# Decoder layers on eight cores: queries and keys projected ahead of values, fewer warm-up matmuls, constants and wide zeros moved

**Profiler page.** How to read it: one execution, slowest core, us unless ns; L and a number is a source line. 1 busy time by engine, 2 the same in 40 slices (tenths; PEclk the granted TensorE clock), 3 DMA queues, 4 the chain that set the end, 5 groups by cost and what they waited for, 6 DMA issues and landing times.

```text
span 203.6 us, 4364 instructions; the slowest of 8 cores (198.8 to 203.6 us)
## 1 busy us (share of the span) xinstructions
PE 180.2 (89%) x1700; PEld 120.8 (59%) x1702; DVE 142.4 (70%) x353; ACT 89.5 (44%) x183; POOL 86.1 (42%) x113
## 2 busy tenths in 40 slices
PE   7998976688994978999988779999999999999991
PEld 5396653445742556657865234445545668889991
DVE  7868555559789477887568765889888686726163
ACT  3047972424600373855353568866675700010000
POOL 8997322599253001000025059787778750000002
PEclk9999999999998799999999579999999999999997
DMA  4899996000000000000000000000000000000000
GB/s 92 229 216 292 354 306 243 3 2 3 3 0 0 0 3 2 0 0 3 3 3 0 0 0 3 0 0 2 5 0 0 3 0 0 3 0 0 0 3 26
DMA packets 2038, 9.17 MB, mean 45 GB/s; under 512 B 353, under 2 KB 866, under 8 KB 1762
## 3 DMA queue, kind: packets, MB, share of 16 engines
q1 hardware_dynamic: 2018, 8.89, 15.3%
HBM read 8.76 MB, written 0.13 MB: 44 GB/s over the span
## 4 chain that ended last, share of the span: by engine, by line
PE 73%; DVE 14%; ACT 6%; issue 3%; POOL 2%; POOLq 0%; DVEq 0%
PE PS L1021 7%; PE PS L905 6%; PE PS L420 4%; PE PS L895 4%; PE PS L505 4%; PE PS L465 3%; PE PS L896 3%; PE PS L609 3%; PE PS L1038 3%; PE PS L921 2%; DVE NMP L1565 2%; PE PS L514 2%; PE PS L877 2%; PE PS L436 2%; DVE NMW L1975 2%
## 5 line engine op out<-in xcount | busy, mean ns | idle before, releaser
L1347 POOL TENSOR_TENSOR SM<-SM,powm 128x1 f32<-128x1 f32 (+2 forms) x12 | 7.3, 611 | 57.7 <-DVE SM L1506 57.6
L1975 DVE TENSOR_REDUCE NMW<-PS 128x1 f16<-128x512 f32 x32 | 20.7, 687 | 7.0 <-PE PS L877 6.5
L1286 ACT ACTIVATE AREA<-PS,LN_LIFT 128x512 f32<-128x512 f32 x32 | 20.3, 684 | 7.3 <-PE PS L896 4.3
L1066 ACT ACTIVATE AREA<-PS,LN_LIFT 128x512 f32<-128x512 f32 (+1 forms) x24 | 14.5, 631 | 19.8 <-PE PS L469 12.6
L1473 POOL TENSOR_TENSOR VP<-VP,AREA 128x512 f32<-128x512 f32 x16 | 20.4, 1272 | 6.6 <-ACT AREA L1286 5.9
L1565 DVE TENSOR_REDUCE NMP<-PS 128x4 f16<-128x512 f32 (+2 forms) x24 | 14.4, 626 | 4.7 <-PE PS L437 4.6
L905 PE MATMUL PS<-AREA,VX 128*64 128x256 f32 x128 | 15.5, 385 | 0.0
L420 PE MATMUL PS<-identb 128*128 128x128 bf16 x196 | 14.5, 233 | 0.6 <-ACT AREA L1066 0.6
L1988 DVE RECIPROCAL V<-PS 128x256 f32<-128x256 f32 x8 | 14.1, 1758 | 1.1 <-PE PS L914 0.8
L895 PE MATMUL PS<-AREA,KHL 128*128 128x512 f16 x32 | 13.3, 416 | 1.7 <-ACT AREA L1279 1.5
L420 PEld LDWEIGHTS PS<-identb 128*128 128x128 bf16 x196 | 13.4, 106 | 1.6 <-ACT AREA L1066 0.8
(11 more groups left out here) (319 smaller groups left out, 423.3 us busy)
## 6 DMA issues: line engine op xcount, KB each, us to landing
W<-in_w SPq DMA_DIRECT2D x1, 3460.0 KB, 29.1
W<-in_w SPq DMA_DIRECT2D x1, 1888.0 KB, 18.4
AREA<-in_convrows SPq DMA_DIRECT2D x1, 768.0 KB, 12.0
AREA<-in_w SPq DMA_DIRECT2D x1, 512.0 KB, 7.8
R<-in_rows SPq DMA_DIRECT2D x1, 512.0 KB, 9.9
W<-in_w SPq DMA_DIRECT2D x1, 416.0 KB, 13.2
W<-in_w SPq DMA_DIRECT2D x1, 259.0 KB, 6.6
W<-in_w SPq DMA_DIRECT2D x1, 256.0 KB, 4.3
```

Source lines behind the costliest of these rows:

```text
L1066: f(PN[:, n % RING, 0:HG * nq], bank(4 + n % 2, 0, HG * nq), func, scale=scale, bias=bias).then_inc(*did("p"))
L1286: f(PX[:, c % 2, kt, :], bank(3 + (NK * c + kt) % 2), ACT.Exp, scale=float(XD) ** -0.5, bias=LN_LIFT[:]).then_inc(*did("px"))
L1975: v.tensor_reduce(NMW[:, c, m:m + 1], bank(1 + n % 2 if n else 3), AX.X, ALU.max, negate=True).then_inc(*did("xmax"))
```

**Old kernel.**

- median of 3 runs: 205.59 us (204.86 to 206.17)
- profiled execution: its own time: 205.29 us
- its span (slowest core, core 2): 203.6 us; the eight cores 198.8 to 203.6 us
- busy: PE, DVE, ACT, POOL: 89%, 70%, 44%, 42%
- share of the chain that ended last: PE, DVE, ACT, POOL: 73%, 14%, 6%, 2%
- granted TensorE clock, core 2: 0 to 60 us, 64 to 70 us, 100 to 204 us: 1.00, 0.72, 0.95
- GpSimd idle after the fourth causal mask (22.35 to 24.84 us): 2.49 us
- ScalarE's squares of the second tile (L1110, at 15.26 us): 0.39 us
- the VectorE operation L1760 (128x128 f32, in and out of SBUF, as L1766): 0.28 us

**Computes.**

```python
def _L0_attn_ref(x, Wq, bq, Wk, bk, Wv, bv, Wo, norm_w):      # 16 heads of 8
    q = split(x @ Wq.T + bq)
    k = split(x @ Wk.T + bk)
    v = split(x @ Wv.T + bv)
    q = _apply_rope(_rmsnorm(q, norm_w), cos, sin)
    k = _apply_rope(_rmsnorm(k, norm_w), cos, sin)
    scores = jnp.einsum('bqhd,bkhd->bhqk', q, k)
    pattern = jnp.square(scores / D_HEAD) * causal            # no softmax
    z = jnp.einsum('bhqk,bkhd->bqhd', pattern, v).reshape(B, S, D_MODEL)
    return x + z @ Wo.T * SCALE
...
x = _layernorm(x + _L0_attn_ref(...))      # squared scores, causal
x = _layernorm(x + _L0_xattn_ref(...))     # softmax, causal, keys from the context
x = _layernorm(x + _L0_ffn_ref(...))       # quantised, depthwise convolution of width 3
x = _layernorm(x + _L1_attn_ref(...))      # window of 32, and 64 latents
x = _layernorm(x + _L1_xattn_ref(...))     # 16 heads of 64, all 256x512 scores ("wide")
x = _layernorm(x + _L1_ffn_ref(...))       # shared and routed experts
```

**Modification.**

1. The projection is split: for each tile bias and product of the 256 columns of queries and keys first, both tiles; then those of the values, tile by tile, into another PSUM bank (7); the values of tile 1 come after the first stack. The transposes of the context move behind the first stack.
2. Fewer fillers: 28 to 6 ahead of the first stack, 49 to 14 ahead of the first scores. The second stack is issued one unit later.
3. ScalarE squares tile 0 as soon as it is scaled, makes its key stacks ahead of the squares of tile 1, and copies the context's transpose last. VectorE copies the raw values of both tiles at once, behind its key stacks.
4. GpSimd writes four constants as 32-bit words instead of 16-bit ones (masks, NMP, maskl and the lower half of QX). Constants for the latent heads move from ahead of its rotation to behind the first four causal masks, two selects of maskl behind the normalised context, and QX's zeros from behind the second layer norm of layer 0's cross-attention to behind the first attention.

```diff
--- before.py
+++ after.py
@@ -89,11 +89,11 @@
 
 
 FILL = {
-    'start': 18, ('stacks', 0): 28, ('stacks', 1): 1, (0, 0, 0): 49, (0, 0, 1): 8, (0, 0, 5): 8,
+    'start': 18, ('stacks', 0): 6, ('stacks', 1): 1, (0, 0, 0): 14, (0, 0, 1): 8, (0, 0, 5): 8,
     ('ffn', 1): 6, ('ffn', 2): 24, ('window', 0): 8, ('to_wide', 0): 2, ('to_wide', 1): 30,
     'sum5': 8, 'logits': 8, 'norm': 16,
 }
-AT_00 = (0, 2, 3, 4)
+AT_00 = (0, 3, 3, 4)
 AT_01 = (1, 2, 3, 4, 4, 5, 5, 1, 1, 2, 3, 4, 6, 7, 10)
 AT_10 = (0, 1, 2, 3, 4, 4, 5, 5)
 AT_11 = (0, 3, 2, 8, 0, 1, 3, 3, 9)
@@ -620,18 +620,23 @@
                 transpose_tile(XIN, t, "xT_ps", "x_in", 16)
             pe.wait_ge(sig["pool_set"], 2)
             pe.wait_ge(sig["bias_in"], 16)
-            def bias0(t):
-
-                mm(bank(2 + t, 0, 384), ones[0:1, :], R[0:1, R_AT["b0"][0]:R_AT["b0"][1]], start=True, stop=False)
-
-            bias0(0)
-            pe.wait_ge(sig["w_in0"], 16)
-            for t in range(NT):
-                if t:
-                    bias0(t)
+            def project0(t, o, a, b):
+
+                b0 = R_AT["b0"][0]
+                mm(o, ones[0:1, :], R[0:1, b0 + a:b0 + b], start=True, stop=False)
+                pe.wait_ge(sig["w_in0"], 16)
                 pe.wait_ge(sig["xT"], t + 1)
-                mm(bank(2 + t, 0, 384), XT[:, tile(t)], weight("qkv0"), start=False, stop=True).then_inc(sig["qkv_ps"], 1)
-            transpose_tiles(CTX, 6, "cT_ps", "ctx_in", (16, 16))
+                mm(o, XT[:, tile(t)], weight("qkv0")[:, a:b], start=False, stop=True).then_inc(sig["qkv_ps"], 1)
+
+            def queries_keys0(t):
+                project0(t, bank(2 + t, 0, 2 * D), 0, 2 * D)
+
+            def values0(t):
+                project0(t, bank(7, t * P, P), 2 * D, 3 * D)
+
+            queries_keys0(0)
+            queries_keys0(1)
+            values0(0)
 
             def stacks(t):
 
@@ -668,6 +673,8 @@
                 mm(bank(1, 0, 2), ones[:], wsum[:], start=True, stop=True).then_inc(*single("wsum"))
 
             stacks(0)
+            transpose_tiles(CTX, 6, "cT_ps", "ctx_in", (16, 16))
+            values0(1)
             attention(0, 0, [nothing, lambda: stacks(1), keys1, square_scales], AT_00)
             attention(0, 1, [lambda: key_stack(0), lambda: key_stack(1), nothing, values1, nothing, nothing, weight_sums] + to_second(0) + lead(1, 0) + to_second(1)[:1], AT_01)
 
@@ -1106,7 +1113,7 @@
                       ACT.Copy).then_inc(*did("qkhi"))
 
             def squares(t):
-                act.wait_ge(sig["qkv_used"], t + 1)
+                act.wait_ge(sig["qs0"], t + 1)
                 f(SQ[:, t, :], bank(2 + t, 0, 2 * D), ACT.Square).then_inc(*did("sq"))
 
             def stacks(t):
@@ -1140,12 +1147,12 @@
                         *did("k4_act" if j == HG - 1 else None))
 
             high_queries(0)
+            squares(0)
+            stacks(0)
+            first_stacks()
+            squares(1)
             act.wait_ge(sig["cT_ps"], 1)
             f(CTXT[:], bank(6, 0, S), ACT.Copy).then_inc(*did("cT"))
-            squares(0)
-            stacks(0)
-            squares(1)
-            first_stacks()
             attention(0, 0, [lambda: high_queries(1), lambda: stacks(1), high_keys, square_scales], AT_00)
             weight_sums()
             attention(0, 1, [lambda: copy_keys(0), lambda: copy_keys(1), nothing, nothing, nothing, nothing, nothing] + to_second(0) + [nothing, nothing] + to_second(1)[:1], AT_01)
@@ -1369,8 +1376,8 @@
                 return [nothing, lambda: inverse_root(1, t)]
 
 
-            g_.memset(masks[:], 0.0).then_inc(*did())
-            g_.memset(NMP[:], 0.0).then_inc(*did())
+            g_.memset(masks[:].bitcast(F32), 0.0).then_inc(*did())
+            g_.memset(NMP[:].bitcast(F32), 0.0).then_inc(*did())
             settle()
             shapes = ((KEY_QUERY, 256, 1, 0), (QUERY_KEY0, 128, -1, 0), (QUERY_KEY1, 256, -1, P))
             for l in range(2):
@@ -1388,23 +1395,6 @@
             g_.memset(VP[1][:], 0.0).then_inc(*did("vp_set"))
             settle()
             g_.memset(ONE8[:].rearrange("p (g c) -> p g c", c=ROWS + DH)[:, :, 0:DH], 1.0).then_inc(*did("one8_set"))
-            g_.memset(VBD[:], 0.0).then_inc(*did())
-            g_.memset(maskl[:], 0.0).then_inc(*did())
-            settle()
-            g_.memset(KHX[0:64, :], 0.0).then_inc(*did())
-            settle()
-            g_.memset(VBD[0:64, :, 8:9], 1.0).then_inc(*did())
-            settle()
-            g_.memset(VBD[64:128, :, 17:18], 1.0).then_inc(*did())
-            settle()
-            g_.memset(KHX[0:1, :], 1.0).then_inc(*did("wide_set"))
-            settle()
-            for t in range(NT):
-                m = maskl[:, t, :].rearrange("p (a n) -> p a n", n=NL)
-                g_.affine_select(out=m, in_=m, compare_op=ALU.is_ge, fill=NEG, base=t * P,
-                                 pattern=[[0, NLH], [-LCH, NL]], channel_multiplier=1).then_inc(*did("latent_set" if t else None))
-            g_.memset(XST[:, 0:1], 0.0).then_inc(*did())
-            g_.memset(XST[:, S + 1:S + 2], 0.0).then_inc(*did())
             def rotated():
 
                 pool.wait_ge(sig["qs0"], 2)
@@ -1424,9 +1414,39 @@
                 pool.wait_ge(sig["qkhi"], 4)
                 g_.tensor_tensor(QE[:, 1, :, 8:16], qq, QE[:, 1, :, 0:8], ALU.subtract).then_inc(*did("qe_pool"))
 
+            def latent_constants():
+
+                g_.memset(VBD[:], 0.0).then_inc(*did())
+                g_.memset(maskl[:].bitcast(F32), 0.0).then_inc(*did())
+                settle()
+                g_.memset(KHX[0:64, :], 0.0).then_inc(*did())
+                settle()
+                g_.memset(VBD[0:64, :, 8:9], 1.0).then_inc(*did())
+                settle()
+                g_.memset(VBD[64:128, :, 17:18], 1.0).then_inc(*did())
+                settle()
+                g_.memset(KHX[0:1, :], 1.0).then_inc(*did("wide_set"))
+                g_.memset(XST[:, 0:1], 0.0).then_inc(*did())
+                g_.memset(XST[:, S + 1:S + 2], 0.0).then_inc(*did())
+
+            def latent_masks():
+
+                settle()
+                for t in range(NT):
+                    m = maskl[:, t, :].rearrange("p (a n) -> p a n", n=NL)
+                    g_.affine_select(out=m, in_=m, compare_op=ALU.is_ge, fill=NEG, base=t * P,
+                                     pattern=[[0, NLH], [-LCH, NL]], channel_multiplier=1).then_inc(*did("latent_set" if t else None))
+
+            def wide_zeros():
+
+                pool.wait_ge(sig["st_ps"], LAYER)
+                g_.memset(QX[0:64, :, :].bitcast(F32), 0.0).then_inc(*did("pool_set"))
+
             rotated()
             attention(0, 0)
+            latent_constants()
             attention(0, 1, [nothing] * 7 + to_next(0), AT_01)
+            wide_zeros()
 
             def ternary(n):
 
@@ -1452,7 +1472,8 @@
             inverse_root(NK, CTX_BLOCK)
             for step in to_next(1):
                 step()
-            g_.memset(QX[0:64, :, :], 0.0).then_inc(*did("pool_set"))
+            pool.wait_ge(sig["cn"], 1)
+            latent_masks()
             for t in range(NT):
                 inverse_root(1, t)
             inverse_root(1, 0, True)
@@ -1635,8 +1656,9 @@
                                 ALU.mult).then_inc(*did("qs0"))
                 settle()
 
-            def raw_values(t):
-                v.tensor_copy(V0[:, t], bank(2 + t, 2 * D, D)).then_inc(*did("qkv_used"))
+            def raw_values():
+                dve.wait_ge(sig["qkv_ps"], 2 * NT)
+                v.tensor_copy(V0[:], bank(7, 0, S).rearrange("p (t n) -> p t n", t=NT)).then_inc(*did())
 
             def rotated():
 
@@ -1731,10 +1753,9 @@
             scaled_angles()
             settle()
             rotated()
-            raw_values(0)
             scaled(1)
-            raw_values(1)
             first_stacks(0)
+            raw_values()
             squared_norms()
             first_values(0)
             query_scales()
```

**Forecast.** The prediction took a chain of waits, not throughput, to bound the kernel in both places; start 2.0, zeros 3.0 and clock 1.0 us off 205.6 gave 199.6 us, range 196.8 to 202.8.

**Outcome.** The edit saved 2.8% of the run time.

The changed kernel takes 199.39 us (median of 4 runs, 198.6 to 201.4) against 205.39 us for the kernel before (4 runs): ratio 0.9718, 95% interval 0.9681 to 0.9756, faster. The profiled execution took 199.63 us; its eight cores span 195.5 to 197.9 us (before: 198.8 to 203.6).

What follows compares the result with a forecast made beforehand.

Steps and rivals of the forecast that it cites:

- The main term: Zeros on the chain ahead of the convolution's transpose: moved to about 32 us and written in half as many words, gain 3.0 us.
- the start: Up to the first attention: 3.0 us less from waits, 1.0 us taken off for TensorE's slow rate, so 2.0 us gain.
- The stall: At 59.35 us, VectorE's 128x128 operation takes 3.37 us instead of 0.28 beside GpSimd's zeros; gain from moving them 3.0 us.
- The zeros' new place: At about 32 us, the zeros (about 1.75 us) meet mostly operations that read PSUM.
- The clock's term: Convolution's tap matmuls behind the pause, 675 ns against 470 ns each: up to 1.6 us come back, 1.0 us counted.
- fillers that ran past their data: Ahead of the first stack: 28 fillers run until 13.79 us, data ready at 11.71; with 6, 2.1 us goes.
- the projection: First projection at the start: projecting 256 columns ahead of the values shrinks its 1.57 us by a third, 0.5 us.
- the slow rate of TensorE: At the start: transposes, context and first scores run at the slow rate with fewer fillers; 1.0 us taken off the gain.
- ScalarE's squares of the second tile: At the start: these squares leave the way of the key stacks, 0.4 us less.
- The latent constants: GpSimd's constants are no term while they fit its 2.5 us pause after the first causal masks.
- The rival in the prediction: Half-rate TensorE through first attention costs 3 us more; zeros stall VectorE near 33 us by 2: about 204.5; no own chance.

**Why the prediction was right.**

The sum said 6.0 us less and 6.0 us was measured (205.39 to 199.39 us, by the slowest core; "mean core" below is the mean span of all eight). The main term held, but that the total fits to 0.2 us is partly luck: the start was put 1.1 us too high, and a gain of 1.0 us that wasn't foreseen made up for it.

**Main cause: GpSimd's memset no longer holds up VectorE, and TensorE behind it.** Writing the zeros of the wide attention's operand as 4096 two-byte words took 3.50 us, and beside it a VectorE scaling of 128x128 in SBUF (the on-chip memory of operands) took 3.37 us instead of 0.28 us, on the chain ahead of the convolution; TensorE waited 2.6 us for it on every core. The kernel before with the zeros alone moved (and written in four-byte words) took 200.20 us (ratio 0.9747, where the whole change has 0.9718); the changed kernel with the two-byte zeros put back took 202.94 us, 3.6 us more. The stall was put at 3.0 us and measured 2.8: from the second attention's last output projection to the end of the convolution's tap matmuls it was 12.3 us before and 8.4 us after, and 1.0 us of the difference is the clock's, below. With the two-byte memset in the old place the scaling took 3.37 us, with a memset of 1.80 us there 1.67 us (one run, 200.50 us), with none 0.28 us. So it is the time that GpSimd writes, not the place in the program or a semaphore. The Trainium skill, page "SBUF — State Buffer", section "SBUF: two separate sides", says that VectorE and GpSimd share one pair of ports, and that a VectorE operation in a mode that uses this pair and a GpSimd operation shut each other out of it for the whole instruction, whichever starts first: "an exclusive lock, not a bandwidth split". The traces agree: the memset started 0.2 us ahead, and the VectorE operation ended within 0.1 us of it in both widths. Not every VectorE operation was held: one on 128x1 that started beside the same memset took its usual 0.21 us.

**The zeros' new place is free, as said.** The prediction put no new stall there. At 32 to 34 us VectorE's maxima, read from PSUM (where TensorE writes its results), took 0.70 us beside the memset, as without it.

**The clock's term held where it was put.** The prediction counted 1.0 us for tap matmuls that no longer run at a lowered clock. Before, the eight of them behind the wait took 5.1 to 5.4 us on five of eight cores and 3.70 on three; after, 3.70 on all: 1.0 us in the mean. Over all kernels that were profiled, the taps were slower on 11 of the 24 cores on which TensorE had waited 2.6 us, on none of the 8 that had waited 0.89 us and on none of the 32 without a wait. From the last tap to VectorE's last operation the changed kernel took 0.4 us longer on the mean core (130.9 instead of 130.5 us). Falls of the granted clock show there in both kernels (before on four cores between 110 and 120 us, after on five between 106 and 117 us and on one from 71 to 78 us); whether they make the 0.4 us isn't shown.

**The start was over-estimated: 2.0 us, and 0.9 us measured** at the first output projection. The first stack (TensorE's transposes of the rotated queries and keys) did come 2.3 us sooner, close to the 2.6 us worked out (2.1 for fillers that ran past their data, 0.5 for the projection). Two terms behind it were wrong. First, the slow rate of TensorE cost more than the 1.0 us put down for it. From the first stack to the first scores TensorE had context, values and 14 fillers to do at that rate, which took 3.4 us, and the stretch grew by 0.8 us; from the first scores to the first output projection it grew by another 0.7 us (7.0 to 7.7 us). On six cores the first twelve score matmuls with the eight fillers among them took 2.2 to 2.3 us instead of 1.55; on the other two TensorE waited 0.75 us for GpSimd's masks. Second, taking ScalarE's squares of the second tile out of the way of the key stacks was counted as 0.4 us, but the key stacks no longer set the time of the scores: they were ready 0.8 us before TensorE, with its own slow work, came to them. The latent constants were said to be no term while they fit GpSimd's pause. They fit it, and still slowed VectorE: four copies beside them took up to 1.82 us instead of 1.14 us, between ScalarE's second stack and the second half's scores. TensorE waited at most 0.32 us for them, and with these constants put ahead of GpSimd's rotation again the kernel was no faster (200.15 us). With the old numbers of fillers and all else of the change the first output projection came 1.8 us later than before; only the smaller numbers of fillers turn this into a gain.

**A gain that wasn't foreseen: 1.0 us between the output projections of tile 0 and tile 1.** Before, TensorE stood still in this stretch on seven of eight cores, for up to 1.9 us; after, on none. With the same warm-up done in 58 fewer matmuls in the kernel before, the pause was gone on all eight cores. So the length of the instruction stream ahead of that point made it. The reading that fits the traces is that a block of TensorE's code came late. A 16 KB block of instructions crossed in this stretch, and on the six cores of the kernel before where it began 7.8 us or more after tile 0's projection, tile 1's came 2.8 to 3.0 us behind the block's start; on the core without the pause the block had begun 4.2 us after. In the changed kernel with the old fillers the pause came back on three cores, in the middle of a group of equal matmuls for which the profile names no wait. The records don't say whose code the block is, and why it came late isn't shown; weight loads were still under way. The Trainium skill, page "Runtime: NRT & Kernel Launch", section "Instruction fetch mechanics", says that an engine's code is refilled in blocks of 16 KiB through a DMA queue of its own while it runs, at a cost it calls "mostly hidden". The trace shows the 16 KB block and its queue, and here it wasn't hidden. What this is worth in the time is less sure: with the pause alone taken away the mean core was 0.8 us shorter and the time of the slowest core the same (ratio 0.9996).

**The rival in the prediction** (TensorE at half rate all through the first attention, the moved zeros stalling VectorE anew) did not come, but its first half was near: with the latent constants ahead of GpSimd's rotation again, TensorE worked at the lower rate around 20 to 23 us on six of eight cores, and the first output projection came 1.8 us later than in the changed kernel.

What stays open. The moved zeros alone gave 4.4 us of the mean core, while putting them back in the changed kernel cost 3.0 us. In the stretch that they act on the two agree (3.8 and 3.7 us). The rest lies elsewhere in the profiled executions: in the first kernel the pause for code was 0.5 us shorter and the part behind the taps 0.5 us shorter, in the second the start was 0.3 us and the part behind the taps 0.3 us shorter. What decides these, the later falls of the granted clock above all, no run told. The later place of the second stack on TensorE was not tried alone, and the changed kernel takes 0.7 us more off the slowest core than the landmarks of the mean core add up to (5.3 us).

**What to carry to other kernels.**

Look in the trace for a VectorE operation on SBUF many times longer than its equals, and for a GpSimd memset that ends with it; then move the memset to where VectorE reads PSUM, and write it in 32-bit words, which halves it. Fillers can cost twice: once where they run past the data that the next step waits for (28 did by 2.1 us, and the 14 that were left still ended 0.8 us behind the key stacks), and once as instructions, since their number moves the point where TensorE needs the next block of code; fewer and wider ones did the same warming here (19 instead of 77). On eight cores compare the spans of all cores as well as the slowest, because a gain of 1 us can vanish in the core with the lowest clock.

**What the runs showed of the hardware.**

- A GpSimd memset went by elements, not bytes: 4096 two-byte words 3.50 us, the same memory as 2048 four-byte words 1.80 us; 1536 and 768 words 1.38 and 0.74 us.
- Where a stop of VectorE made TensorE wait 2.6 us, the granted clock fell behind it on 11 of 24 cores of three kernels (eight taps at 5.1 to 6.4 us instead of 3.70); behind a wait of 0.89 us it fell on none of eight, in a single execution.
- A VectorE scaling of 128x128 in SBUF ended with the GpSimd memset beside it (3.37 us beside 3.50, 1.67 beside 1.80, 0.28 alone); one on 128x1 took 0.21 us beside the memset and without it, and maxima read from PSUM 0.70 us.
- In the first 14 us the fillers ran at 107 ns each, half the rate of the later 56 ns, though the profile has the granted clock at 1.00 there; only durations show it.
- A pause of TensorE that fits a wait for its own code shows as an idle time put down to another engine (here to a VectorE result that had been there 0.84 us before TensorE went on) or as "issue" in the middle of equal matmuls.
